# One query tile moved from HBM to TensorE, another the other way, loads issued in another order, and the plan drawn anew

### Which function is being tuned?

```python
# per batch: x 512 x 128, context 77 x 96
x = x + tanh(g_xattn[0]) * cross_attention_16_heads(layernorm(x), ctx)        # 'X', 0
x = x + tanh(g_ffn[0])   * ffn0(layernorm(x))                                 # 'F'
x = x + tanh(g_xattn[1]) * cross_attention_16_heads(layernorm(x), ctx)        # 'X', 1
x = x + tanh(g_ffn[1])   * mixture_of_experts(layernorm(x))                   # 'M', 64 experts, top 8

def ffn0(inputs):                     # six nodes, each an attention with 8 heads of 16
    nodes = {-1: inputs}
    lind = 0
    for c in range(6):
        nsrc = min(c + 1, 5)
        snode = c - nsrc
        eq, ek, ev = lind + nsrc - 1, lind, lind + nsrc // 2
        q = ew[c, 0] * (nodes[c - 1] @ We[eq] + be[eq])
        k = ew[c, 1] * (nodes[snode] @ We[ek] + be[ek])
        v = ew[c, 2] * (nodes[snode + nsrc // 2] @ We[ev] + be[ev])
        nodes[c] = act_w[c] * mha(q, k, v, Wq[c], Wk[c], Wv[c], Wo[c]) + q
        lind += nsrc
    return layernorm(nodes[5])
```

### Which lines change?

Unit (0, 0) takes the place of (1, 1) in `FAST`: its queries are laid out by TensorE and those of (1, 1) go through HBM. The bulk loads get a fixed order (`LOADS`). The planner's estimates for the read of a query tile through HBM go from 2.3 to 3.6 us, for that of a key tile from 2.9 to 4.0 us, and for `load_f` from 4.6 to 2.2 us. `TURNS`, `LIFT`, `BY_DVE` and `X_BY_ACT` (which engine makes which copy) are new throughout. The entries of `LIFT` are left out here.

```diff
--- before.py
+++ after.py
@@ -43,13 +43,13 @@
 TILE_KEYS = [('F', 0, t) for t in range(NT)]
 KEYS_BY_DMA = (0, 2)
 BY_DVE = [
-    ('ctxT', 'F', 0, 0), ('ctxT', 'F', 0, 1), ('ctxT', 'F', 0, 2), ('ctxT', 'F', 0, 3), ('ctxT', 'F', 1, 0), ('ctxT', 'F', 2, 3), ('ctxT', 'F', 4, 0),
-    ('ctxT', 'F', 5, 0), ('kx', 'F', 0, 1, 0), ('mT', 'F', 0, 3, 0), ('mT', 'F', 1, 0, 0), ('mT', 'F', 1, 1, 0), ('mT', 'F', 1, 2, 0),
-    ('mT', 'F', 2, 0, 0), ('mT', 'F', 2, 2, 0), ('mT', 'F', 5, 0, 1), ('otc', 'F', 0, 0), ('otc', 'F', 0, 2), ('otc', 'F', 1, 0), ('otc', 'F', 1, 1),
-    ('otc', 'F', 2, 2), ('otc', 'X', 0, 0), ('otc', 'X', 0, 1), ('prep', 1), ('prepB',), ('qx', 'F', 1, 1, 1), ('qx', 'F', 4, 0, 0), ('vb', 2),
-    ('xT', 'F', 0), ('xq', 1, 0),
+    ('ctxT', 'F', 0, 1), ('ctxT', 'F', 0, 2), ('ctxT', 'F', 1, 1), ('ctxT', 'F', 1, 2), ('ctxT', 'F', 2, 2), ('ctxT', 'F', 4, 0), ('ctxT', 'F', 5, 0),
+    ('ctxT', 'X', 0, 0), ('ctxT', 'X', 0, 1), ('ctxT', 'X', 0, 2), ('kx', 'F', 0, 1, 1), ('mT', 'F', 0, 2, 0), ('mT', 'F', 0, 3, 0),
+    ('mT', 'F', 1, 2, 0), ('mT', 'F', 1, 3, 0), ('mT', 'F', 3, 0, 1), ('mT', 'F', 4, 0, 1), ('mT', 'F', 5, 0, 1), ('otc', 'F', 0, 3),
+    ('otc', 'F', 1, 1), ('otc', 'F', 1, 2), ('otc', 'X', 0, 0), ('otc', 'X', 0, 1), ('prep', 1), ('prep', 2), ('prep', 4), ('qx', 'F', 2, 0, 0),
+    ('vb', 0), ('vb', 2), ('xT', 'F', 2), ('xT', 'X0', 0), ('xq', 0, 3), ('xq', 1, 0),
 ]
-FAST = [(1, 1), (2, 0), (3, 0), (4, 0), (5, 0)]
+FAST = [(0, 0), (2, 0), (3, 0), (4, 0), (5, 0)]
 KEYS = [('X', 0, -1)] + TILE_KEYS + [('F', c, -1) for c in range(1, NN)] + [('X', 1, -1)]
 
 
@@ -58,13 +58,16 @@
 EDGES_USED = [('prep', c) for c in range(NN)] + [('prepb', c) for c in ALONE] + [('prepB',)] * bool(TOGETHER)
 
 
+LOADS = [('load_f', 0), ('load_f', 1), ('load_sel', 'Q'), ('load_f', 2), ('load_sel', 'K'), ('load_f', 3), ('load_f', 4), ('load_f', 5), ('load_sel', 'R')]
+
+
 def biases(c):
 
     return ('prepb', c) if c in ALONE else ('prepT',)
 
 
 SCALED = [c for c in range(NN) if c]
-X_BY_ACT = [(0, 0, 0), (0, 0, 1), (0, 1, 0), (0, 1, 2), (0, 1, 3), (0, 2, 0), (0, 3, 0), (0, 3, 3), (1, 0, 0), (1, 0, 1)]
+X_BY_ACT = [(0, 0, 0), (0, 1, 1), (0, 1, 2), (0, 2, 0), (0, 2, 2), (0, 3, 0), (0, 3, 1), (0, 3, 3), (1, 0, 0), (1, 0, 1)]
 HALVES = [(3, 0), (4, 0), (5, 0)]
 
 
@@ -250,9 +253,9 @@
             if by_pe:
                 work[('kx',) + k + (0,)], work[('kx',) + k + (1,)] = ([pe(1600), by(('kx',) + k + (g,), 512)] for g in range(2))
             else:
-                work[('kw',) + k], work[('kr',) + k] = [('SP', 1.4, 1.4), dma(2.0, 2.8) if w > 128 else dma(.6, 1.4)], [('SP', .4, .4), dma(4.4, 5.3) if w > 128 else dma(1.3, 2.9)]
+                work[('kw',) + k], work[('kr',) + k] = [('SP', 1.4, 1.4), dma(2.0, 2.8) if w > 128 else dma(.6, 1.4)], [('SP', .4, .4), dma(4.4, 5.3) if w > 128 else dma(1.5, 4.0)]
     for c in range(NN):
-        work['load_f', c] = [('SP', .9, .9), dma(1.25, 4.6)]
+        work['load_f', c] = [('SP', .9, .9), dma(1.25, 2.2)]
         work['prep', c], work['pn', c] = [('PE', .67, .95), by(('prep', c), 384) if c in SCALED else dve(384)], [pool(256)]
         if c in SCALED:
             work['pe', c] = [pool(384)]
@@ -267,7 +270,7 @@
             for g in range(2):
                 work['qx', 'F', c, t, g] = [pe(1600), by(('qx', 'F', c, t, g), 512)]
         else:
-            work['qw', 'F', c, t], work['qr', 'F', c, t] = [('SP', 1.4, 1.4), dma(.6, 1.35)], [('SP', .4, .4), dma(.8, 2.3)]
+            work['qw', 'F', c, t], work['qr', 'F', c, t] = [('SP', 1.4, 1.4), dma(.6, 1.35)], [('SP', .4, .4), dma(1.0, 3.6)]
         attention('F', c, t)
         if c < NN - 1:
             work['wo', c, t] = [('PE', .44, .64), ('DVE', .26, .28)]
@@ -432,68 +435,67 @@
           ('load_f', 0): 6.7, ('load_sel', 'K'): 6.7, ('load_sel', 'Q'): 6.7, ('load_sel', 'R'): 6.7, ('bz',): 8.6, ('prep', 0): 14.5, ('prepb', 0): 14.5, ('xv', 1): 17.0, ('kb', 'X', 1, -1): 17.0}
 
 TURNS = [
-    ('F', 2, 0), ('F', 4, 0), ('F', 2, 1), ('F', 5, 0), ('F', 1, 1), ('X', 0, 0), ('F', 1, 3), ('X', 0, 3), ('F', 0, 2), ('F', 2, 3), ('F', 0, 0),
-    ('X', 0, 1), ('F', 1, 2), ('X', 1, 0), ('F', 0, 3), ('F', 2, 2), ('X', 0, 2), ('F', 1, 0), ('F', 3, 0), ('F', 0, 1),
+    ('F', 2, 3), ('F', 0, 0), ('F', 1, 1), ('F', 0, 3), ('F', 0, 1), ('F', 5, 0), ('X', 1, 0), ('F', 0, 2), ('F', 1, 2), ('X', 0, 2), ('F', 2, 2),
+    ('F', 1, 0), ('F', 2, 0), ('F', 2, 1), ('F', 1, 3), ('X', 0, 1), ('X', 0, 3), ('F', 3, 0), ('X', 0, 0), ('F', 4, 0),
 ]
 UNIT_STEPS = ('qx', 'qw', 'qr', 's', 'mp', 'mT', 'st', 'pv', 'otc', 'otT', 'ctxT')
 
 LIFT = {
...
 }
 WINDOW = 0.09
 SEED, NOISE = 3672, 0.5
@@ -604,8 +606,7 @@
                     ready[u, 0] = max([LOADED.get(u, 0.0)] + [ends[b, last[b]] + HOP for b in need[u]])
     assert all((s_, last[s_]) in ends for s_ in work), 'a step never comes'
     warm = {s_: min(WARM_MOST, int((gap - WARM_LEAVE) / (WARM_EACH if starts[s_, 0] > WARM_FROM else FIRST_EACH))) for s_, gap in idle.items() if gap > WARM_GAP and starts[s_, 0] > FIRST_GAP and s_[0] in MISC + SCORES + ('st',)}
-    loads = [s_ for s_ in order['SP'] if s_[0] in ('load_f', 'load_sel')]
-    order['SP'] = loads + [s_ for s_ in order['SP'] if s_ not in loads]
+    order['SP'] = LOADS + [s_ for s_ in order['SP'] if s_ not in LOADS]
     return {e: [('init',)] + order[e] + [('moe',)] for e in ('PE', 'ACT', 'DVE', 'Pool', 'SP')}, warm, in_bank, sequence
 
 
```

More of the change, by code:

```diff
@@ L440 @@
 LIFT = {
[12 rows of a table removed]
-    'load_f 1': -37.2, 'load_f 2': 2.5, 'load_f 3': -81.2, 'load_f 4': -13.8, 'load_f 5': -8.6, 'load_moe': -5.5, 'load_moe ': 173.0,
[3 rows of a table removed]
-    'load_sel': -40.9, 'load_sel ': -2.2, 'load_sel K': 12.4, 'load_sel Q': -8.9, 'load_sel R': -2.8, 'load_sel_e': -1.8, 'load_sel_e ': -54.1,
[15 rows of a table removed]
-    'prep F5': 4.8, 'prepB': -51.7, 'prepB ': 30.3, 'prepT': 4.4, 'prepb': 3.7, 'prepb 0': -21.9, 'prepb 5': -15.2, 'prepb F0': -3.7, 'prepb F5': -3.7,
[23 rows of a table removed]
[12 rows of a table added]
+    'load_f 2': 16.3, 'load_f 4': -4.6, 'load_moe': 10.1, 'load_moe ': 24.9, 'load_moe 0': 4.0, 'load_moe 1': 13.7, 'load_moe 10': -49.0,
+    'load_moe 11': 1.0, 'load_moe 12': -32.4, 'load_moe 13': 8.1, 'load_moe 14': -44.1, 'load_moe 15': -21.5, 'load_moe 17': 3.6, 'load_moe 18': -20.2,
+    'load_moe 19': -1.1, 'load_moe 20': 36.9, 'load_moe 23': -12.0, 'load_moe 3': -27.8, 'load_moe 4': -40.9, 'load_moe 5': 51.6, 'load_moe 6': -39.8,
+    'load_moe 8': -93.0, 'load_moe 9': 27.4, 'load_sel': 3.5, 'load_sel ': -6.3, 'load_sel K': -36.0, 'load_sel Q': 66.0, 'load_sel R': 43.4,
[14 rows of a table added]
+    'prep 4': -0.7, 'prep F0': 2.8, 'prep F1': 0.1, 'prep F2': -86.9, 'prep F3': 15.2, 'prep F4': -39.1, 'prep F5': 26.6, 'prepB': 29.0, 'prepB ': 72.1,
[24 rows of a table added]
 }
```

### What did one profiled run look like?

One profiled execution on the slowest core, in us unless ns is written; L12 is line 12 of the kernel. 1 busy time (PEld: TensorE's weight loads), 2 busy tenths in 40 slices (PEclk: granted clock), 3 DMA queues, 4 the chain that ended last, 5 costly groups with the idle time before them and its releaser, 6 DMA issues. The chain is left out here.

```text
span 237.7 us, 7497 instructions; the slowest of 8 cores (230.0 to 237.7 us)
## 1 busy us (share of the span) xinstructions
PE 218.8 (92%) x2828; PEld 176.6 (74%) x2828; DVE 159.5 (67%) x412; ACT 134.1 (56%) x300; POOL 60.7 (26%) x107
## 2 busy tenths in 40 slices
PE   6999499899999999999899997999999889989996
PEld 5787397797888857666587764776877677779995
DVE  4875536678979799799924496999549144256472
ACT  3499733444868652853888474969853606243300
POOL 5610225883602452520711840000000020000000
PEclk9999769999999999999999999999999999999999
DMA  5797911472769758777169358500160000000000
GB/s 88 173 199 118 391 47 30 107 169 65 182 160 275 166 168 183 146 232 211 34 187 239 93 176 209 172 3 0 30 243 3 0 3 0 3 0 3 0 0 15
DMA packets 24979, 26.86 MB, mean 113 GB/s; under 512 B 13248, under 2 KB 19136, under 8 KB 24320
## 3 DMA queue, kind: packets, MB, share of 16 engines
q1 hardware_dynamic: 24832, 26.25, 43.3%
q10 hardware_dynamic: 112, 0.13, 0.2%
HBM read 20.02 MB, written 6.36 MB: 111 GB/s over the span
## 5 line engine op out<-in xcount | busy, mean ns | idle before, releaser
L1283 ACT ACTIVATE pt<-bank 128x512 f32<-128x512 f32 x112 | 57.9, 617 | 6.0 <-PE bank L1016 5.8
L1508 DVE TENSOR_REDUCE nm<-bank 128x1 f32<-128x512 f32 x88 | 55.5, 682 | 2.5 <-PE bank L990 2.3
L1016 PE MATMUL bank<-qaf,kaf 112*128 112x128 bf16 x480 | 33.5, 219 | 1.0 <-issue 0.3
L1016 PEld LDWEIGHTS bank<-qaf,kaf 112*128 112x128 bf16 x480 | 28.6, 97 | 6.3 <-issue 2.8
L1034 PE MATMUL bank<-pt,vf 128*32 128x128 f32 x896 | 30.5, 276 | 0.3 <-ACT pt L1283 0.3
L990 PE MATMUL bank<-kaf,qaf 96*128 96x512 bf16 x88 | 24.8, 380 | 1.9 <-issue 1.4
L1034 PEld LDWEIGHTS bank<-pt,vf 128*32 128x32 f32 x896 | 22.7, 109 | 4.3 <-issue 1.2
L1675 POOL TENSOR_TENSOR rstd<-ve,neghalf 128x1 f32<-128x1 f32 x11 | 6.1, 552 | 67.8 <-DVE ve L1337 54.8
L890 PE MATMUL bank<-q_consts 128*128 128x128 f32 x136 | 21.8, 288 | 0.4 <-DMA q_consts<-in_q_consts 0.4
L1511 DVE TENSOR_REDUCE ft<-bank 128x4 f32<-128x512 f32 x32 | 20.2, 683 | 2.3 <-PE bank L996 2.2
L1536 DVE RECIPROCAL rec<-bank 128x8 f32<-128x8 f32 (+1 forms) x20 | 4.4, 220 | 24.2 <-PE bank L1041 23.7
(11 more groups left out here) (192 smaller groups left out, 409.4 us busy)
## 6 DMA issues: line engine op xcount, KB each, us to landing
kaf<-k_parts SPq DMA_DIRECT2D x5, 768.0 KB, 6.1
edge<-in_f_edges SPq DMA_DIRECT2D x6, 384.0 KB, 14.7
wg<-in_moe_gate SPq DMA_DIRECT2D x8, 256.0 KB, 5.1
wu<-in_moe_up SPq DMA_DIRECT2D x8, 256.0 KB, 5.7
edge<-in_moe_down SPq DMA_DIRECT2D x8, 256.0 KB, 4.6
qaf<-q_parts SPq DMA_DIRECT2D x10, 192.0 KB, 4.3
k_parts<-kp SPq DMA_DIRECT2D x5, 384.0 KB, 3.1
k_parts<-kp SPq DMA_DIRECT2D x5, 256.0 KB, 3.7
```

Source lines behind the costliest of these rows:

```text
L1016: last = pe.matmul(bank[:, P * r:P * r + P], kk[0:KROWS, h, P * kt:P * kt + P], q[0:KROWS, h, :], start=True, stop=True)
L1283: act.activation(pt(s_)[:, :, :], bank[:, :].rearrange("p (a t) -> p a t", a=4), ACT.Exp, scale=float(DH[kind]) ** -0.5).then_inc(sems['ex ...
L1508: dve.tensor_reduce(m[:, h:h + 1], bank[:], AX.X, ALU.max, negate=True).then_inc(sems[read(s_)], 1)
```

### How long did it take before?

| what | value |
|---|---|
| time, median of 3 runs | 239.41 us (237.59 to 239.89) |
| time of the profiled execution | 239.43 us |
| its span on the slowest core, core 0 | 237.7 us |
| spans of the 8 cores | 230.0 to 237.7 us |
| busy on core 0: PE, DVE, ACT, POOL | 218.8, 159.5, 134.1, 60.7 us |
| longest single waits of PE on core 0 | 2.6 us (line 1008, for ACT, line 1189), 1.4 us (line 990) |
| longest single wait of PE on core 6 | 2.1 us (line 996, scores of node 0) |
| wait of PE at line 929 for POOL, which scales an edge | 0.8 us on core 0, 1.0 us on core 6 |
| issue to landing, edge weights (6 transfers) | median 14.7 us |
| issue to landing, `selqf` (SELQ), `wu` (SELK), `kaf` (the rows of `load_sel` R) | 11.7, 17.8, 15.5 us |

### What happened to the run time?

The edit saved 1.3% of the run time.

The changed kernel took 234.81 us (median of 4 runs, 234.12 to 236.03) against 239.65 us of the kernel before (median of 4, 237.59 to 240.3). The ratio is 0.987, with a 95% interval of 0.982 to 0.992. In a later session the changed kernel was run again: 0.979 (0.974 to 0.984).

What follows compares the result with a forecast made beforehand. The prediction took TensorE to bound the kernel (busy 218.8 of 237.7 us on core 0), with only its gaps and lost clock to win. The slowest core gains about 3 us: 239.4 - 3 = 236.4 us, range 232.8 to 240.2 us.

Steps and rivals of the forecast that it cites:

- The products move no sum: Whole kernel: unit (0, 0) gains the two layout steps that (1, 1) loses, and the VectorE split goes along.
- The slowest core decides: All cores: core 2 kept the full clock and took 231.7 us, cores 0 and 6 did not, 237.7 and 236.9 us.
- Core 6's wait at the scores of node 0: Scores of node 0, core 6: 2.1 us wait plus about 1.4 us of low clock; 1.5 to 3 of 3.5 us won.
- On core 0 the wait for edge 1 goes: Core 0, 23 to 32 us: edge 1's 0.8 us scaling wait goes, the earlier wait may recur; 1 to 2 us won.
- Unit (1, 1)'s trip is hidden: Round trip of unit (1, 1) through HBM: other work is at hand meanwhile, so it costs 0 to 0.5 us.
- The sum, 3 us, and 236.4 us: Whole kernel: the slowest core gains about 3 us, 239.4 - 3 = 236.4 us.
- The other side: Key tiles still delay scores; a new gap drops one core's clock, 3.5 us: 242 us. Slower by over 1%: chance 0.16.

### Why was the prediction right, and where it missed?

The main cause of the measured outcome: the waits early in the run, and the half clock that came after some of them, are gone on nearly all cores, and the slowest core sets the time. With the kernel before, 66 of 200 cores (25 runs of eight) ran at half clock for some us; with the changed kernel 3 of 64 did. Cores that kept the clock took as long in both, 231.3 to 231.5 us. Before, the core that set the time was one that had lost clock in 19 of 25 runs, with the changed kernel in 2 of 8. In the profiled runs the slowest core's span went from 237.7 to 233.0 us, 4.7 us, beside a gain of 4.84 us in the medians (239.65 to 234.81 us). Waits and clock cost about the same: core 0 of the kernel before had a mean clock of 0.986, which is 3.3 us of its 237.7 us, and its TensorE was idle for 3.4 us in the stretch from 23 to 32 us.

Which part of the change does it was tried in the kernel before. Laying out query tile (0, 0) on TensorE, with (1, 1) left there, cut the cores with a drop from 34 of 72 to 14 of 72; with the new load order as well they were 4 of 64, beside 18 of 80 before on that chip. The new load order alone left 11 of 32, beside 17 of 56. Neither kernel with six units on TensorE was faster (0.997 and 1.002): their cores at full clock were 1.8 and 0.8 us slower, and the second also met the late low clock told at the end, which the slowest core had in 5 of its 8 runs and in 3 of 10 of the kernel before. To send (1, 1) through HBM instead frees TensorE of that work, but in the old plan, with the steps placed by hand, it put a wait of up to 3.2 us at its scores (1.014, and 1.011 with the new load order). The changed kernel with the old load order stood for 2.5 to 5.6 us at the product that first needs the weights of edge 1 (1.012).

So no kernel with only the new load order or only the new plan was shown to be faster than the kernel before, and in the old plan it took the moved tile and the load order together to make drops rare. Two things are not shown. No run has the new plan with (1, 1) on TensorE and (0, 0) through HBM, so whether that plan needs the moved tile stays open. And that the new plan has room for the round trip of (1, 1) is shown by the changed kernel as a whole, not by a run of the plan alone.

- *The products move no sum; only waits and clock can be won.* Right: the median span of full-clock cores moved by 0.1 us.
- *The slowest core decides, and cores differ by their clock.* Right, and it carried the forecast.
- *Core 6's wait at the scores of node 0 and the 3 us at half clock after it: 1.5 to 3 of 3.5 us won, since other scores are there to run.* Right in the main. The wait was for query tile (0, 1), whose read landed 0.09 us before the product. The changed kernel runs the scores of (0, 2) ahead of it. Over the eight traced cores waits of over 1 us at these scores went from four (1.1, 1.5, 2.6 and 2.1 us) to one. That one is core 6's own: it still stood for 1.6 us for the same tile, and in 49 to 58 us its TensorE was idle for 2.0 us, where it was idle for 2.2 us before. What was won on it there is the clock, which stayed at 1.00. Core 6 went from 236.9 to 232.2 us, 4.7 us, more than the 3.5 us that the step had in all; a wait of 1.0 us for the scaling of an edge is gone there too.
- *On core 0 the wait for edge 1 goes, the wait before it may come again: 1 to 2 us won.* Undersized. On core 0 all of it went: idle 3.4 us of TensorE in 23 to 32 us became 0.06 us, the clock stayed at 1.00, and its span went from 237.7 to 230.7 us. The low clock that it had before also lasted longer than the 2.5 us of loss counted for it, since it did not end at 32 us. Core 0, kernel before:

```profile
32.00:35.00 3.00, 3.00 (x35) 2.84 (x37) 1.61 (x5) 1.61 (x3) 0.00 (x0) 0.68 0.02 6
```

- *Unit (1, 1)'s trip is hidden, 0 to 0.5 us.* Wrong on one traced core of eight: core 2 waited for 1.7 us right before the first scores of (1, 1). In a second traced run of the changed kernel two cores did, for 1.0 and 2.3 us, and the latter was the slowest of its run, at 234.2 us. The timeline of core 2, changed kernel (start, length, engine, line and operation):

```profile
88.73 0.39 PE L1068 MATMUL bank<-node_t,wm 128*128 128x128 f32 x2
90.85 0.81 PE L991 MATMUL bank<-kaf,qaf 96*128 96x512 bf16 x3 [1.73 <-issue]
```

  All three cores kept their clock, so the wait cost its own length and no more.
- *The sum, 3 us, and 236.4 us.* The time was within the range, and 1.6 us under the point. The step that was mis-sized is the gain of the slowest core. It was put together from partial gains on two cores, and these do not add: core 0, the slowest, stood for only 0.4 us at the scores of node 0, so by the prediction's own terms it had 1 to 2 us to win, not 3. That the point came as near as it did is in part luck. In fact the drops went on nearly all cores together; the slowest core then comes close to the others, and the gain is the distance between them, 4.7 us.
- *The other side: a gap opened elsewhere.* It did not come with a loss of clock in the changed kernel, but its mechanism was no mere form: the same swap in the old plan opened just such a gap at 80 us, and gave 240.09 us.

### What carries over to other kernels?

When every core runs the same program and the slowest sets the time, read the spans and clocks of all cores first: the distance between the slowest and those at full clock is what can be won without shortening the plan. A wait costs its own length, and can cost some us of half clock after it: here the clock fell after waits of 2.1 and 2.6 us, but not after others of 2.0 and 2.3 us. So shorten long waits, and take the first round trips off the path. A load order and a plan that uses the loads belong together: the new plan with the old order was slower (1.012) than the kernel before.

### What did the runs show of the hardware?

**A wait that a late instruction fetch may have caused, and that the profile gave to another engine.** In the kernel before, core 0 stood for 2.62 us ahead of a transpose. The profile names ACT, line 1189, but core 2 had done the same transpose after 0.19 us. The timelines of core 0 and core 2, kernel before:

```profile
24.02 0.60 PE L1008 MATMUL bank<-q_consts,xs 128*77 128x128 f32 x4
27.24 1.11 PE L1008 MATMUL bank<-q_consts,xs 128*77 128x128 f32 x4 [2.62 <-ACT xs L1189]
```

```profile
24.62 0.63 PE L1008 MATMUL bank<-q_consts,xs 128*77 128x128 f32 x4 [0.19 <-issue]
```

The records of the transfers hold one 16 KB instruction fetch near that time on each core; they do not name the engine that it is for. For the five cores on which TensorE was idle before this transpose:

| core, kernel before | fetch starts | lands | transpose starts | TensorE idle |
|---|---|---|---|---|
| 3 | 21.63 us | 22.62 us | 24.30 us | 0.11 us |
| 2 | 22.04 us | 23.09 us | 24.62 us | 0.19 us |
| 6 | 23.38 us | 24.46 us | 25.98 us | 0.30 us |
| 7 | 24.15 us | 25.14 us | 26.73 us | 2.02 us |
| 0 | 24.70 us | 25.79 us | 27.24 us | 2.62 us |

The transpose starts 1.45 to 1.68 us after the landing on each. With the load order changed alone, two cores that were idle before it for 1.5 and 1.2 us started it 1.96 and 2.08 us after the landing, so the distance is not fixed. On core 0 the transfers kept the 16 DMA engines busy all the while (share 1.01 to 1.03 in 23 to 29 us). That TensorE waits for this fetch, and that the fetch queues behind the bulk loads, are readings of these records, which no run isolates. The Trainium skill, Runtime: NRT & Kernel Launch, section Instruction fetch mechanics, states that an engine's instruction memory is refilled by DMA in blocks of 16 KiB and calls the cost of crossing such a boundary mostly hidden. The block size agrees with the 16 KB records here; if the reading is right, the cost was not hidden here but up to 2.62 us.

**A clock between the two levels.** In one session, that of the kernel with both tiles on TensorE and the new load order and of the changed kernel with the load of selection matrix R moved from the last place to the fourth, many cores ran from about 210 us to the end at a granted clock of 0.81. On core 1 of the latter, TensorE had been at 1.00 and busy 10.67 of 12 us before it, then 12.00 of 12 us. Such cores show a mean of 0.98. It came and went with the session and hit the kernel before too, so it explains neither the gain of the changed kernel, whose cores never had it in the runs compared, nor the losses by the swap; in the ratio of 1.002 for both tiles with the new load order it can have a part.
